# Two additions of vectors per block of a graph network, from VectorE to GpSimd

## What was changed

The two additions are issued by GpSimd. VectorE signals when the rows are multiplied; GpSimd waits, adds, and signals; VectorE waits for that signal before the residual and, in layers 1 and 2, before the dot products. The transfer that adds the graph's input onto the third block's result is behind GpSimd's own addition. Declarations of semaphores are left out here.

```diff
+            def base_moved(k):
+                rows = feat[stream(k)][:, :, :]
+                pool.wait_ge(base_scaled_done, nth(k + 1))
+                if nth(k) == 0:
+                    pool.wait_ge(base_vectors_done, 1)
+                g.tensor_tensor(rows, rows, vector_of(base_b, slot(k)[0]), ALU.add).then_inc(base_ready, 1)
+
+            def block_moved(k):
+                rows = feat[stream(k)][:, :, :]
+                pool.wait_ge(block_scaled_done, nth(k + 1))
+                g.tensor_tensor(rows, rows, vector_of(beta2_b, slot(k)[0]), ALU.add).then_inc(block_ready, 1)
...
                 if ffn(k - 1):
                     pool.wait_ge(ffn_var, nth(k))
                     power("ffn").then_inc(ffn_rstd, 1)
+                if ffn(k):
+                    base_moved(k)
...
                     power("att").then_inc(att_rstd, 1)
+                if ffn(k - 1):
+                    block_moved(k - 1)
...
-                    pool.wait_ge(third_done, b + 1)
+                    pool.drain()
                     may_wait()
                     g.dma_start(feat[b % STREAMS][:, :, :], x_v[b], accum_op=ALU.add).then_inc(skip_added, 16)
...
+                elif n == 0:
+                    dve.wait_ge(block_ready, nth(STEP_OF[l - 1, slot(k)[1]] + 1))
+                    carry(0, 1)
...
-                v.tensor_tensor(rows, rows, vector_of(g1_b, slot(k)[0]), ALU.mult)
-
-            def base_moved(k):
-                rows = feat[stream(k)][:, :, :]
-                dve.drain()
-                v.tensor_tensor(rows, rows, vector_of(base_b, slot(k)[0]), ALU.add)
+                v.tensor_tensor(rows, rows, vector_of(g1_b, slot(k)[0]), ALU.mult).then_inc(base_scaled_done, 1)
...
                 if h == 0:
-                    dve.drain()
+                    dve.wait_ge(base_ready, nth(k + 1))
                     dve.wait_ge(down_out, FT * nth(k + 1))
...
-                v.tensor_tensor(rows, rows, vector_of(g2_b, slot(k)[0]), ALU.mult)
-
-            def block_moved(k):
-                rows = feat[stream(k)][:, :, :]
-                dve.drain()
-                done = v.tensor_tensor(rows, rows, vector_of(beta2_b, slot(k)[0]), ALU.add)
-                if skip_at(k) is not None:
-                    done.then_inc(third_done, 1)
-                dve.drain()
+                v.tensor_tensor(rows, rows, vector_of(g2_b, slot(k)[0]), ALU.mult).then_inc(block_scaled_done, 1)
...
                 if ffn(k):
-                    base_moved(k)
                     low_part(k, 2)
...
-                if ffn(k - 1):
-                    block_moved(k - 1)
```

More of the change, by code:

```diff
@@ L220, in gnn_kernel @@
         ffn_shift = sem("ffn_shift")
-        third_done = sem("third_done")
+        base_scaled_done = sem("base_scaled_done")
+        block_scaled_done = sem("block_scaled_done")
         skip_var = sem("skip_var")
@@ L233, in gnn_kernel @@
         mask_made = sem("mask_made")
+        base_vectors_done = sem("base_vectors_done")
+        base_ready = sem("base_ready")
+        block_ready = sem("block_ready")
         diag_made = sem("diag_made")
@@ L321, in may_wait, with vector_of @@
                 pool.drain()
+            def vector_of(vec, l):
+                return vec[:, l:l + 1, :].to_broadcast([P, NT, D])
+            def base_moved(k):
[8 more added lines that the diff above has]
+                g.tensor_tensor(rows, rows, vector_of(beta2_b, slot(k)[0]), ALU.add).then_inc(block_ready, 1)
             def step(k):
@@ L746, in base_vectors @@
                 rows = base_b[:, :, :].rearrange("p l d -> p (l d)")
-                v.tensor_tensor(rows, rows, wh[:, 0:FFN_LAYERS, :].rearrange("p l d -> p (l d)"), ALU.add)
-                dve.drain()
+                v.tensor_tensor(rows, rows, wh[:, 0:FFN_LAYERS, :].rearrange("p l d -> p (l d)"), ALU.add)\
+                 .then_inc(base_vectors_done, 1)
             def last_vectors():
```

## The program it belongs to

```python
# three blocks, l = 0, 1, 2
h = layernorm(x + agg, g1[l], beta1[l])
ff = gelu(h @ W1[l] + b1[l]) @ W2[l] + b2[l]
x = layernorm(h + ff, g2[l], beta2[l])
# then
x = _layernorm(x_in + x)
x = _layernorm(x + last_attention(x))
```

## Baseline

| | |
|---|---|
| median of three runs | 1950.82 us (1950.01 to 1951.78) |
| the profiled execution: time, span | 1951.21 us, 1949.5 us |
| TensorE busy | 1823.1 us, 94% |
| VectorE (DVE) busy | 1596.7 us, 82% |
| ScalarE (ACT) busy | 1509.5 us, 77% |
| GpSimd (POOL) busy | 324.6 us, 17% |
| the two additions, on VectorE | 58.8 us each, 48 times |

### Its profile

The page is one execution under the profiler, slowest core; times in us unless marked ns, Lnnn a source line. Parts: engine busy times, 40 slices in busy tenths (PEclk is TensorE's granted clock), DMA queues, the critical chain, the costliest instruction groups (busy, mean ns, idle before and its releaser), DMA issues.

```text
span 1949.5 us, 32714 instructions
## 1 busy us (share of the span) xinstructions
PE 1823.1 (94%) x11108; PEld 1631.6 (84%) x11108; DVE 1596.7 (82%) x4746; ACT 1509.5 (77%) x2638; POOL 324.6 (17%) x418
## 2 busy tenths in 40 slices
PE   2799999999999999999999999999999999998854
PEld 2689899998889889889888898988889988987743
DVE  2587777778998898998898988889898788898775
ACT  2587777788888888888878888887878888867743
POOL 0010011021203122102121020302111202121220
PEclk9899999999999999999999999999999999999976
DMA  6201000010102020101010020202001101011110
GB/s 168 73 22 44 12 12 4 1 14 12 36 1 47 4 44 12 25 12 36 12 30 18 12 36 1 47 1 44 1 15 22 15 1 25 4 14 23 25 22 22
DMA packets 53285, 47.33 MB, mean 24 GB/s; under 512 B 15360, under 2 KB 51456, under 8 KB 53120
## 3 DMA queue, kind: packets, MB, share of 16 engines
q0 software_dynamic: 26112, 18.88, 7.0%
q1 hardware_dynamic: 22064, 25.56, 3.9%
q10 hardware_dynamic: 4944, 0.81, 0.3%
HBM read 47.34 MB, written 8.39 MB: 29 GB/s over the span
## 4 chain that ended last, share of the span: by engine, by line
PE 72%; DVE 13%; DVEq 5%; issue 5%; ACT 2%; ACTq 1%; POOL 1%; POOLq 0%; DMA 0%
PE yb L1059 21%; PE fb L1044 21%; PE ab L1007 16%; PE tb L892 7%; PE ab L1020 3%; PE ab L1081 3%; DVE top L663 2%; DVEq L662 2%; DVE prob L632 2%; DVE gl L696 2%; DVEq L660 1%; DVE top L659 1%; DVE stats L583 1%; ACTq L383 1%; PE tb L1095 1%
## 5 line engine op out<-in xcount | busy, mean ns | idle before, releaser
L1059 PE MATMUL yb<-w2h,gh 128*128 128x256 f32 x1536 | 452.1, 294 | 2.3 <-DVE gl L696 2.3
L1059 PE MATMUL yb<-w2l,gh 128*128 128x256 f32 x1536 | 429.2, 279 | 0.0
L1059 PE MATMUL yb<-w2h,gl 128*128 128x256 f32 x1536 | 428.8, 279 | 0.0
L426 ACT ACTIVATE gh<-fb,b_col 128x512 fp32r<-128x512 f32 x384 | 266.1, 693 | 178.0 <-PE fb L1044 128.1
L317 POOL TENSOR_TENSOR rstd<-veps,minus_half 128x4 f32<-128x4 f32 x128 | 154.7, 1208 | 1344.2 <-DVE veps L591 1343.8
L696 DVE TENSOR_TENSOR gl<-gf,gh 128x512 fp32r<-128x512 f32 x384 | 265.6, 692 | 131.6 <-PE yb L1059 89.5
L1007 PE MATMUL ab<-feat,prob 128*128 128x256 f32 x1536 | 340.7, 380 | 1.0 <-DVE prob L688 1.0
L1007 PEld LDWEIGHTS ab<-feat,prob 128*128 128x128 f32 x1536 | 289.0, 190 | 39.1 <-DVE prob L688 1.4
L1059 PEld LDWEIGHTS yb<-w2h,gh 128*128 128x128 f32 x1536 | 291.2, 190 | 10.2 <-DVE gl L696 5.0
L1059 PEld LDWEIGHTS yb<-w2l,gh 128*128 128x128 f32 x1536 | 290.7, 189 | 4.1
L1059 PEld LDWEIGHTS yb<-w2h,gl 128*128 128x128 f32 x1536 | 290.2, 189 | 0.0
(11 more groups left out here) (86 smaller groups left out, 2895.1 us busy)
## 6 DMA issues: line engine op xcount, KB each, us to landing
feat<-in_x SPq DMA_DIRECT2D x16, 512.0 KB, 4.0
mask<-in_adj POOLq DMA_DIRECT2D x16, 512.0 KB, 5.6
feat<-in_x POOLq DMA_DIRECT2D x16, 512.0 KB, 6.2
out<-prob SPq DMA_DIRECT2D x16, 512.0 KB, 3.2
feat<-in_L_gnn_W SPq DMA_DIRECT2D x12, 512.0 KB, 4.8
mask<-in_adj POOLq DMA_DIRECT2D x64, 32.0 KB, 2.1
attn_b_w<-in_L_gnn_attn_w ACTq DMA_DIRECT2D x1, 768.0 KB, 5.6
g_b<-in_L_gnn_g SPq DMA_DIRECT2D x2, 384.0 KB, 17.4
```

Source lines behind the costliest of these rows:

```text
L426: ac.activation(gh[:, hidden(k, f), :], fb[f % 2][:, :], ACT.Gelu, bias=bias)
L1059: last = te.matmul(rows, g[:, i, t * P:(t + 1) * P], w[:, l, f, :], start=(f == 0 and n == 0 and t % 2 == 0), stop=(f == FT - 1 and n == 2 ...
```

## Measured

Change in run time: +0.27%.

The changed kernel takes 1956.33 us (median of nine runs, 1953.53 to 1958.63), the kernel before 1950.82 us beside it. The ratio is 1.0027, with a 95% interval of 1.0017 to 1.0038: slower by about 5.3 us. The profiled execution has a span of 1954.3 us.

The account below looks back on a forecast made before the run. The prediction took TensorE to bound the kernel where the change acts. From about 1951 us it took off 4 us of TensorE's wait and added 2 us for waits and GpSimd's later powers: 1949 us, range 1940 to 1960 us.

Parts of the forecast that it names:

- 4 us gained: At TensorE's 8.8 us wait for VectorE's dot products' sum: half of it counted as gained, about 4 us.
- 2 us lost: Over the whole run: added waits and GpSimd's later powers, estimated at 1 to 3 us, entered in the sum as 2.
- the strongest way to slower: VectorE's operations stand still while GpSimd adds: 160 us more load, TensorE begins to wait, 1965 us; chance one in four.
- TensorE bounds the kernel: Where the change acts, between 500 and 1500 us: TensorE is busy 989.7 of 1000 us, VectorE 882.4.
- a lighter VectorE gives back little: Between 500 and 1500 us: at most the 10.3 us that TensorE idles there can be given back.
- the added waits cost 1 to 3 us: Over the whole run: the added waits, with GpSimd's later powers, cost an estimated 1 to 3 us.
- GpSimd's addition takes 2.9 us: Addition over 1024 columns on GpSimd: about 2.9 us, the result complete at about 1015.8, before the dot products at 1017.59.

## Review

### Why the prediction was wrong

The main cause of the measured outcome: while GpSimd runs an addition of two tensors over 1024 columns, VectorE's operations that read two tensors from SBUF stand still until it ends. The operation met most often is the four-column shift of a layer norm, which follows GpSimd's reciprocal root directly, just as GpSimd goes on to an addition: 81 of 128 shifts took about 2.3 us instead of 0.16 us. VectorE got back 117.6 us of additions and lost 175.7 us in shifts. With the same waits and a GpSimd operation of the whole length that reads one tensor (and leaves out the vectors), the kernel took 1944.29 us, 0.9959 of the kernel before (0.9946 to 0.9973); with the additions it took 1956.33 us, 1.0027 (1.0017 to 1.0038). So the move by itself is worth about 0.4%, and the holding costs about 0.7%.

The prediction forecast 1949 us: 4 us gained and 2 us lost, from 1951. Its steps, one by one:

- The step that failed is the weight given to the contention of the two engines. It was named as the strongest way to slower, at one in four and 1965 us, and left out of the sum, because no row of the kernel before showed GpSimd at such work. It is what happened. Its size was off as well: it was priced as if all of VectorE stood still for each addition, 160 us net. Measured were 58 us net on VectorE (175.7 - 117.6), as only its work with two tensors is held, and only while an addition runs.
- The prediction also took the load of VectorE as the price of that contention. What counted was where a held operation stands. A step here is the program's work for one block, about 43 us where at least two graphs stand in the last layer at once, as in the steps numbered 12 and 20. In step 12 the attention norm's shift waited for the addition, the norm started 2.5 us later in the step than before, and TensorE idled 1.71 us before its transposes; then its granted clock fell to 1.2 GHz for 3.4 us. That step became 2.55 us longer and step 20, built alike, 2.72 us, while 26 of the 47 steps became shorter by 0.1 to 0.6 us. About two thirds of the loss in these two steps, against the kernel before, is TensorE's longer busy time at the lower clock (1.84 and 1.80 us), the rest is idle time (0.71 and 0.92 us).
- That TensorE bounds the kernel, and that a lighter VectorE gives back little, was right in kind. The term was mis-sized: 4 us were counted, as half of TensorE's wait for the dot products. With the additions cut to 4 of 1024 columns, and all waits kept, the kernel took 1943.37 us, 0.9958 of before, which is 8 us. The gain came in other places as well: steps 12 and 20, which but for one near the end have the most work for VectorE, became 2.06 and 1.46 us shorter.
- That the added waits cost 1 to 3 us did not show: the kernel with four columns has them all and is the fastest, and with GpSimd busy for the whole length behind the same waits it took 1944.29 us.
- That GpSimd's addition takes 2.9 us and is ready before the dot products was near: it took 2.3 to 3.3 us, the trace has no wait of VectorE for it, and TensorE's wait for the dot products fell from 8.8 to 4.6 us.

The range, 1940 to 1960 us, held the measured time, but the sum in it pointed to faster: a gain of 4 us and waits that do not show, with the loss that decided left out.

The first explanation after the result fell too. It said that the attention norm's shift, held by the addition onto the result, is the whole loss. With that addition alone on GpSimd these shifts were still held, and the kernel took 1950.79 us, no slower than before (ratio 0.9994, 0.9985 to 1.0002). With the other addition alone it took 1952.84 us (1.0001, 0.9992 to 1.0011). Only both together lose: in step 12 TensorE idles 2.19 or 2.39 us with one of them, 2.17 us before, and 2.88 us with both, and only then does its clock fall there. Sparing the shifts took back about two thirds of the loss and brought no gain: with the additions started behind the shift the kernel took 1953.64 us (1.0009, 1.0000 to 1.0018), and with shifts that read one tensor 1952.69 us (1.0008, 0.9999 to 1.0017), as the next operations with two tensors were held.

The Trainium skill, GPSIMD Engine Reference, section Specifications, says that GpSimd's interfaces to SBUF are shared with VectorE, with contention for VectorE's operations that have two SBUF inputs. The traces agree for the additions, and show it as a wait for the whole rest of the addition (2.31 us for an operation of 0.16 us). Beside GpSimd's operation with one tensor, though, 146 such operations of VectorE kept their usual length.

Left open: why an operation of GpSimd with one tensor still holds a shift for some 0.85 us, and whether it is the number of tensors or the kind of operation on GpSimd that decides; and why the clock falls in step 20 and not in step 12 with the additions behind the shift, where TensorE idled longer at a stretch in step 12 (2.90 us against 2.30 us); and whether the change has a part in step 46, near the end, which was 3.44 us longer in its trace, but where TensorE idles and its clock falls in every kernel.

### What to carry to other kernels

Before work is moved from VectorE to GpSimd, look up which operations of VectorE will run beside it: here those that read two tensors from SBUF waited until a long two-tensor operation of GpSimd was done, so a small one in a chain can cost more than the large one that was moved. If GpSimd's part reads one tensor, or is short, the move can pay: with such parts the kernel was 0.4% faster. And judge a shift of load by the steps that have no slack, since here two steps lost 5.3 us while 44 others together gained 2.6 us.

### What the runs showed of the hardware

- Beside GpSimd's additions the holding goes by whole operations and both ways: VectorE's shift of 0.16 us ended with GpSimd's addition after 2.31 us, and an addition that met a subtraction of VectorE took 2.79 instead of 2.34 us.
- It is not every operation of GpSimd that holds so: 57 operations of VectorE with two tensors ran at their usual length inside GpSimd's reciprocal root on four columns, and 146 inside its addition of a constant over 1024 columns, which let a held shift go with 1.7 us still to run.
- Operations of VectorE with one tensor and a scalar per partition ran at about 0.20 us each while GpSimd added.
- On GpSimd, adding a constant over 128x1024 took 2.77 us at the least, longer than adding a vector with two tensors read (2.33 us).
- After 1.71 us of idle time in step 12, and 0.77 us more soon after, TensorE was granted the lower clock for 3.4 us. With the additions behind the shift it idled 2.90 us at one stretch in step 12, and the clock stayed.
